# Attention mask added on VectorE during the search for the maximum, and each step's store moved two graphs back

### What does this kernel compute?

```python
def _L1_gnn_ref(seq_inputs, Wq, bq, Wk, bk, Wv, bv, Wf, bf, graph_mask):
    NUM_HEADS = 6
    HEAD_SIZE = 384 // NUM_HEADS
    NEG = -9000000000000000.0
    q = _heads(seq_inputs @ Wq + bq)
    k = _heads(seq_inputs @ Wk + bk)
    v = _heads(seq_inputs @ Wv + bv)
    scores = jnp.einsum('bhqd,bhkd->bhqk', q, k) / np.sqrt(HEAD_SIZE)
    bias = jnp.where(graph_mask, 0.0, NEG)[:, None]
    probs = jax.nn.softmax(scores + bias, axis=-1)
    ctx = jnp.einsum('bhqk,bhkd->bhqd', probs, v)
    ...
    return ctx @ Wf + bf

x = _layernorm(x + _L0_gnn_ref(x, adj, ...), axis=-1)
x = _layernorm(x + _L1_gnn_ref(x, ..., adj), axis=-1)
x = _layernorm(x + _L2_gnn_ref(x, adj, ...), axis=-1)
x = _layernorm(x + _L3_gnn_ref(x, adj, ...), axis=-1)
```

### What was edited?

Scores are no longer masked by TensorE. VectorE adds the mask to each 256-wide half of a head's scores while it looks for the maximum, writes the masked scores to SBUF (`masked`), and negates the maximum in an instruction of its own; ScalarE reads the masked scores from SBUF. In every step SyncE stores the graph two back, where steps in and next to the attention layer stored the graph one back.

```diff
--- before.py
+++ after.py
@@ -143,7 +143,6 @@
         w_hi = sb("w_hi", [P, 4, KC, C], f16)
         w_lo = sb("w_lo", [P, 4, KC, C], f16)
         ident = sb("ident", [P, P])
-        ident_bf = sb("ident_bf", [P, P], bf16)
         head_of = sb("head_of", [P, KC, HEADS])
         part_of = sb("part_of", [P, HEADS])
         pick = sb("pick", [P, 2, HEADS, N], f16)
@@ -176,6 +175,8 @@
         neg_adj = sb("neg_adj", [P, 2, NT, N], f16)
         rden = sb("rden", [P, NT, HEADS])
         row_max = sb("row_max", [P, 2, NT])
+        neg_max = sb("neg_max", [P, 2, NT])
+        masked = sb("masked", [P, 2, NT, N])
         settled = sb("settled", [P, NT])
         stats = sb("stats", [P, NT, 6])
         mean_var = sb("mean_var", [P, NT, 2])
@@ -424,6 +425,7 @@
         v_ready = Signal(sem("v_ready"), B, (ATT,))
         s_ready = Signal(sem("s_ready"), B, (ATT,), MH // 2)
         max_ready = Signal(sem("max_ready"), B, (ATT,), MH)
+        max_found_att = Signal(sem("max_found_att"), B, (ATT,), MH)
         p_ready = Signal(sem("p_ready"), B, (ATT,), MH)
         pt_ps_ready = Signal(sem("pt_ps_ready"), B, (ATT,), MH)
         pt_hi_ready = Signal(sem("pt_hi_ready"), B, (ATT,), MH)
@@ -628,7 +630,6 @@
                 split_weights_lo(dve, 0, H)
                 dve.wait_ge(const_ready, 2)
                 prepare_rows(dve, 0)
-                nc.vector.tensor_copy(ident_bf[:, :], ident[:, :])
                 src = row_pq[:, 2:4].rearrange("p (w o) -> p w o", o=1).to_broadcast([4, 2, P])
                 nc.vector.tensor_copy(pick_row[0:4, :, :], src)
                 nc.vector.tensor_copy(pick_sd16[:, :], pick_sd[:, :])
@@ -650,11 +651,9 @@
                     load_res(sp, g)
                     if exists(g.next()) and is_gat(g.next()):
                         flatten_d(sp, g.next())
-                    b, older = g.prev(), g.prev().prev()
-                    if is_gat(g) and is_gat(b) and is_gat(older):
+                    older = g.prev().prev()
+                    if exists(older):
                         store(sp, older)
-                    if exists(b) and (is_att(g) or is_att(b) or is_att(g.next())):
-                        store(sp, b)
 
                     following = g.layer + 1
                     if g.is_number(1) and following < LAYERS:
@@ -890,20 +889,16 @@
                     if j == 0:
                         pe.wait_ge(q_split.sem, q_split.at(g))
                         pe.wait_ge(k_split.sem, k_split.at(g))
-                        pe.wait_ge(negm_ready.sem, negm_ready.at(g))
                     pe.wait_ge(pt_lo_ready.sem, pt_lo_ready.at(g, 2 * j))
-                    for i in range(2):
-                        nc.tensor.matmul(ps_b[:, i, :], ident_bf[:, :],
-                                         neg_mask[g.p][:, :, :].rearrange("p t k -> p (t k)"), start=True, stop=False,
-                                         skip_group_check=True)
                     for t in range(NT):
                         for q_part, k_part in ((0, 0), (0, 1), (1, 0)):
                             for i in range(2):
                                 r = i * DH
                                 last = nc.tensor.matmul(ps_b[:, i, t * N:(t + 1) * N],
                                                         qT[g.p][r:r + DH, q_part, j, t * P:(t + 1) * P],
-                                                        kT[g.p][r:r + DH, k_part, j, :], start=False,
-                                                        stop=(q_part == 1), skip_group_check=True)
+                                                        kT[g.p][r:r + DH, k_part, j, :],
+                                                        start=(q_part == 0 and k_part == 0), stop=(q_part == 1),
+                                                        skip_group_check=True)
                     last.then_inc(s_ready.sem, 1)
 
                 def transpose_probs(g, h):
@@ -1232,8 +1227,8 @@
                     act.wait_ge(max_ready.sem, max_ready.at(g, h + 1))
                     act.wait_ge(pt_ps_ready.sem, pt_ps_ready.at(g, h - 1))
                     for t in range(NT):
-                        last = nc.scalar.activation(probs[:, h % 2, t, :], ps_b[:, h % 2, t * N:(t + 1) * N],
-                                                    ACT.Exp, bias=row_max[:, h % 2, t:t + 1])
+                        last = nc.scalar.activation(probs[:, h % 2, t, :], masked[:, h % 2, t, :],
+                                                    ACT.Exp, bias=neg_max[:, h % 2, t:t + 1])
                     last.then_inc(p_ready.sem, 1)
 
                 def keep_probsT_hi(g, h):
@@ -1250,7 +1245,7 @@
                 def negate_mask(g):
 
                     act.wait_ge(mask_loaded.of(g), mask_loaded.at(g))
-                    act.wait_ge(s_ready.sem, s_ready.at(g.before()))
+                    act.wait_ge(max_ready.sem, max_ready.at(g.before()))
                     nc.scalar.activation(neg_mask[g.p][:, :, :], mask[:, g.p], ACT.Copy, scale=NEG, bias=-NEG)\
                         .then_inc(negm_ready.sem, 1)
 
@@ -1489,8 +1484,17 @@
                 def max_scores(g, h):
                     dve.wait_ge(s_ready.sem, s_ready.at(g, h // 2 + 1))
                     dve.wait_ge(p_ready.sem, p_ready.at(g, h - 1))
-                    nc.vector.tensor_reduce(row_max[:, h % 2, :], ps_b[:, h % 2, :].rearrange("p (t k) -> p t k", t=NT),
-                                            AX.X, ALU.max, negate=True).then_inc(max_ready.sem, 1)
+                    if h == 0:
+                        dve.wait_ge(negm_ready.sem, negm_ready.at(g))
+                    nc.vector.memset(neg_max[:, h % 2, :], 0.0)
+                    for t in range(NT):
+                        last = nc.vector.tensor_tensor_reduce(
+                            masked[:, h % 2, t, :], ps_b[:, h % 2, t * N:(t + 1) * N], neg_mask[g.p][:, t, :], 1.0, -3e38,
+                            ALU.add, ALU.max, accum_out=row_max[:, h % 2, t:t + 1])
+                    last.then_inc(max_found_att.sem, 1)
+                    dve.wait_ge(max_found_att.sem, max_found_att.at(g, h + 1))
+                    nc.vector.tensor_scalar(neg_max[:, h % 2, :], row_max[:, h % 2, :], -1.0, None, ALU.mult)\
+                        .then_inc(max_ready.sem, 1)
 
                 def keep_probsT_lo(g, h):
                     dve.wait_ge(pt_hi_ready.sem, pt_hi_ready.at(g, h + 1))
```

### Where does the old version spend its time?

The page is one execution under the profiler, slowest core; times in us unless marked ns, Lnnn a source line. Parts: engine busy times, 40 slices in busy tenths (PEclk is TensorE's granted clock), DMA queues, the critical chain, the costliest instruction groups (busy, mean ns, idle before and its releaser), DMA issues.

```text
span 2497.3 us, 72283 instructions
## 1 busy us (share of the span) xinstructions
PE 2337.7 (94%) x26721; PEld 1830.7 (73%) x26816; DVE 2038.8 (82%) x3661; ACT 1442.8 (58%) x2603; POOL 1374.1 (55%) x1329
## 2 busy tenths in 40 slices
PE   6899999996889999999999889999999999999995
PEld 4677778785667776767776568787878778787874
DVE  4999999996566565666666599999999999999997
ACT  3566666664555555555555456666666666666664
POOL 2576767775232332323232157676776777776776
PEclk9999999998999999999999999999999999999998
DMA  2222222221111111111111122222222222222221
GB/s 62 94 72 72 81 80 73 71 78 47 61 60 41 59 43 57 48 51 60 41 59 42 59 76 74 68 81 80 77 73 73 83 82 73 68 81 81 77 74 56
DMA packets 149888, 167.74 MB, mean 67 GB/s; under 512 B 45222, under 2 KB 149808, under 8 KB 149808
## 3 DMA queue, kind: packets, MB, share of 16 engines
q1 hardware_dynamic: 114992, 158.25, 19.9%
q10 hardware_dynamic: 34816, 8.40, 1.5%
HBM read 115.09 MB, written 50.33 MB: 66 GB/s over the span
## 4 chain that ended last, share of the span: by engine, by line
PE 62%; DMA 4%; ACT 4%; DVE 3%; issue 2%; POOL 1%; SPq 1%; ACTq 0%; DVEq 0%; POOLq 0%
PE ps_o L780 7%; PE ps_b L756 7%; PE ps_h L260 6%; PE ps_h L262 6%; PE ps_h L261 6%; PE ps_t L276 5%; DMA x_in<-x_kept 4%; PE ps_o L771 4%; PE ps_h L858 4%; PE ps_t L716 3%; PE ps_b L913 2%; PE ps_h L254 2%; PE ps_b L903 2%; PE ps_o L925 2%; ACT x_out L318 2%
## 5 line engine op out<-in xcount | busy, mean ns | idle before, releaser
L1396 DVE SCALAR_TENSOR_TENSOR buf_a<-ps_b,mask 128x512 f16<-128x512 f32 x1152 | 766.2, 683 | 46.8 <-PE ps_b L756 39.9
L780 PEld LDWEIGHTS ps_o<-buf_b,buf_a 128*128 128x128 f16 x9216 | 413.3, 97 | 85.5 <-DVE buf_a L1396 3.7
L780 PE MATMUL ps_o<-buf_b,buf_a 128*128 128x66 f16 x9216 | 450.4, 193 | 3.2 <-DVE buf_a L1396 3.2
L260 PE MATMUL ps_h<-w_hi,x_hi 128*128 128x384 f16 x1338 | 439.5, 328 | 9.8 <-DVE x_lo L1369 7.5
L756 PE MATMUL ps_b<-s_parts,pick 128*128 128x256 f16 x2304 | 440.4, 273 | 3.7 <-DVE buf_a L1396 3.5
L262 PE MATMUL ps_h<-w_hi,x_lo 128*128 128x384 f16 x1338 | 439.4, 328 | 0.0
L261 PE MATMUL ps_h<-w_lo,x_hi 128*128 128x384 f16 x1338 | 439.1, 328 | 0.0
L756 PEld LDWEIGHTS ps_b<-s_parts,pick 128*128 128x128 f16 x2304 | 203.2, 98 | 78.9 <-DVE buf_a L1396 4.5
L1100 ACT ACTIVATE x_hi<-ps_t 128x768 f16<-128x768 f32 x128 | 103.7, 810 | 253.0 <-PE ps_t L276 253.0
L1235 ACT ACTIVATE probs<-ps_b,row_max 128x256 f32<-128x256 f32 x384 | 150.6, 481 | 139.1 <-DVE row_max L1492 139.1
L302 POOL TENSOR_TENSOR var_eps<-mean_var,eps_whole 128x2 f32<-128x2 f32 x32 | 7.3, 229 | 405.0 <-DVE mean_var L296 405.0
(11 more groups left out here) (127 smaller groups left out, 5579.8 us busy)
## 6 DMA issues: line engine op xcount, KB each, us to landing
x_kept<-x_out SPq DMA_DIRECT2D x96, 384.0 KB, 2.5
x_in<-x_kept SPq DMA_DIRECT2D x96, 384.0 KB, 3.4
x_res<-x_kept SPq DMA_DIRECT2D x96, 384.0 KB, 3.2
x_in<-in_x SPq DMA_DIRECT2D x32, 384.0 KB, 3.4
x_res<-in_x SPq DMA_DIRECT2D x32, 384.0 KB, 3.2
out_x<-x_out SPq DMA_DIRECT2D x32, 384.0 KB, 2.4
mask<-in_adjT ACTq DMA_DIRECT2D x96, 64.0 KB, 1.9
pick<-s_parts SPq DMA_DIRECT2D x192, 6.0 KB
```

Of the source, the lines that this page charges most:

```text
L260: nc.tensor.matmul(dst, x_part, w_hi[:, w, k, :], start=(k == 0), stop=False)
L780: last = nc.tensor.matmul(sums[:, t, h % HALF].rearrange("p r e -> p (r e)"), w_att[:, h % NW, m, t * P:(t + 1) * P], vals[g.p][:, r, m, h ...
L1396: nc.vector.scalar_tensor_tensor(w_att[:, h % NW], ps_b[:, h % 2, :].rearrange("p (m n) -> p m n", m=NT), 0.0, mask[:, g.p], op0=ALU.is_lt ...
```

### What were the times without the change?

| what | value |
|---|---|
| median of 3 runs | 2497.81 us (2494.86 to 2497.95) |
| profiled execution, its own time | 2499.15 us |
| its span in the trace | 2497.3 us |
| TensorE matmul busy over the span | 2337.7 us (94%) |
| VectorE busy over the span | 2038.8 us (82%) |
| ScalarE busy over the span | 1442.8 us (58%) |
| TensorE busy, 600 to 1400 us | 731.12 us of 800, granted clock 0.98 |
| VectorE busy, 600 to 1400 us | 485.77 us of 800 |
| ScalarE busy, 600 to 1400 us | 430.65 us of 800 |

### What was expected?

The prediction took TensorE to bound the kernel in the attention layer, busy 731 of 800 us. Its terms: 2497.8 - 50 - 37 + 27 = about 2438 us; it predicted 2440 us, range 2412 to 2482.

### What happened to the run time?

The kernel now needs 2.5% less time.

The changed kernel takes 2432.94 us (median of 4 runs, 2428.16 to 2437.81) against 2496.34 us, a ratio of 0.975 with a 95% interval of 0.9724 to 0.9775. On a second chip it was 2432.91 against 2499.46 us, 0.9729 (0.9715 to 0.9742).

A forecast was written before the change was run, and what follows sets the result against it.

The forecast's parts named there:

- The wait for x vanishes: Attention layer: with the store two graphs back, the load of x goes out one step earlier and TensorE's wait vanishes, -50 us.
- the clock: TensorE in the attention layer: a steadier clock could add a few us of gain, not counted in the sum.
- The mask matmuls leave TensorE: TensorE's stream in the attention layer: the mask matmuls, 37.4 us in the records, go away, up to -37 us.
- VectorE gives back 19 to 28 us: VectorE's added work makes TensorE lose 0.6 to 0.9 us a step at the division and next score pair.
- A head: VectorE's maximum for one head: from 0.69 us to an estimated 1.15 us, or 1 us more for two heads.
- a tiny operation: VectorE's negation of the maximum, counted within some 0.3 us for everything besides the two 256-wide passes of a head.
- The other side: VectorE's fused add-and-maximum needs about 0.85 us, 1.3 us more a head, 244 us over 192 heads: about 2570 us; slower 0.12.
- the main term: Attention layer: moving the store two graphs back removes TensorE's wait for the load of x, -50 us.

### Why was the prediction right, and which of its terms were off?

The main cause of the gain is the store. With the store alone moved two graphs back and the mask left on TensorE, the kernel took 2437.8 us where the kernel before took 2503.4 on the same chip; with both parts the ratio was 0.973 to 0.975, with the store alone 0.975 to 0.976. On one chip the whole change and the store alone took 2432.9 and 2439.9 us against 2499.5: of the gain of 66.6 us, 59.6 are the store's and 7 are what the mask's move adds.

**The wait for x vanishes, -50 us.** Right in mechanism, and too small. The store waited on SyncE's queue for a normalisation that the next step does, and the load behind it came late; TensorE waited 49.8 us for x in 30 waits, and in the changed kernel no such wait is left. The store alone brought 60 to 66 us. The prediction took only the wait and set the clock down as a few us: with the store alone TensorE's idle time in the attention stretch fell by 50 us (67.2 to 17.2) and the same number of matmuls took 13.9 us less, while the mean granted clock there rose from 0.98 to 1.00. By 80 us windows some 8 of the 13.9 us are the clock: of its two levels (2.4 and 1.2 GHz) the lower one came back in three of eight windows before (0.94, 0.98, 0.98) and in none with the store moved; the rest is not settled. Nor is it shown that the waits for x lower the clock: with the mask moved and the stores left as they were, TensorE waited 44.6 us for x and the clock fell in one window only.

**The mask matmuls leave TensorE, -37 us.** Right: with the store moved, a kernel without any mask work took 2396.2 us against 2437.8 with the mask on TensorE, 41.7 us less. With the stores left as they were the mask's move brought 21.5 us (2481.9 against 2503.4), and the wait for x stayed at 44.6 us; on top of the store it adds only 7.

**VectorE gives back 19 to 28 us, at the division and the next score pair.** One of the two places was right, and the sum was too small. TensorE waits 16.9 us in 27 waits for the divided attention, 0.63 us a wait, where the kernel without mask work has 2.0 us. The next score pair loses nothing: its weight loads wait 8.4 us for VectorE with and without the added work. The second place is the transposes of the probabilities, where the matmuls wait 8.5 us against 3.2. A head as a rule takes 0.95 us where 1.15 were forecast (from 894.80 us, its first pass, to 895.75, that of the next head). But the whole give-back is 35 to 38 us: 41.7 less the 7 that the mask's move keeps, or 0.9729 against 0.9577 of 2500 us for the kernel without mask work, which ran on another chip. What the prediction had wrong was to price the negation as a tiny operation. It takes 0.17 us alone, but up to 1.58 us when a GpSimd operation on SBUF runs beside it, as at the first head of the second pair, while GpSimd splits q (1.02 us from 925.97 us): 65.7 us for 192 of them, where 192 times 0.17 are 32.6. Its delay goes through the exponentials to TensorE's transposes. With the negation done by a reduction instead, at the same place with the same waits, all 192 took 0.154 to 0.157 us and the kernel 2417.8 us, on one chip 21.7 us more than the kernel without mask work. So the negation cost 13 to 17 us (35 less 21.7, or a ratio of 0.9659 against 0.9729). Of the 21.7 us that are left, 15 are the waits for the division, which stay at 16.9 us; the rest, in which ScalarE's slower exponentials (504 against 477 ns) may have a part, was not taken apart.

The Trainium skill (SBUF — State Buffer, section "Who interferes with whom") says that VectorE and GpSimd share one pair of SBUF ports under an exclusive lock, that `tensor_scalar` can enter a mode that takes it, and that `tensor_reduce` never contends on this chip. The runs agree: 0.17 to 1.58 us for the one, 0.154 to 0.157 us for the other. The lock itself is the page's explanation; the runs show that the operation ends with GpSimd's and that its kind decides.

**The other side, a fused add-and-maximum at twice the price (2570 us).** Out: one fused pass takes 419 ns where a plain pass of the same width takes 476, and by busy time 0.38 us (146.8 us for 384) where the plain one takes 0.42 (39.0 us for 93). The sum of this rival has a slip: 1.3 us for each of 192 heads are 250 us, not 244.

So 2440 us came true at 2433 because terms were too small in opposite directions: the store brought 10 to 16 us more than its wait and the mask matmuls some 5 us more than their time in the records, and VectorE cost 8 to 11 us more than the 27 us in the sum. The mechanism of the main term was right; that the sum came within 7 us is in part luck.

### What carries over to other kernels?

A store that waits in an in-order DMA queue delays every load behind it, so read the queue's own waits beside TensorE's: here one graph's delay of the store was worth more (60 to 66 us) than all the matmuls that the change took away (42 us). Work that is taken off the busiest engine is not a gain until the engine that takes it over has been followed through its tightest phase: of 42 us of matmuls 7 remained, and 20 with the negation done by a reduction. And where a tiny operation has a mean far above its median, look at what runs beside it at that moment before blaming its size.

### What did the runs show of the hardware that was not expected?

- A VectorE multiplication of 128x2 fp32 elements, SBUF to SBUF, took 0.17 us as a rule and up to 1.58 us beside a GpSimd operation on SBUF of 1.64 us, ending 0.02 to 0.03 us after it; a reduction over the same elements took at most 0.157 us beside the same operation.
- The fused add-and-maximum over 128x256 from PSUM was no slower than a plain pass (419 ns against 476 ns), but reads its accumulator in an instruction of its own, 82 ns.
- ScalarE's exponential gained nothing from reading the masked scores from SBUF in place of PSUM: a median of 504 ns in the changed kernel against 476 ns in the kernel before.
